# Layer norm bias on ScalarE, a new order of the feed-forward steps, and a rebuilt preparation of the recurrence

## The edit

In the stack, the addition of the layer norm bias leaves VectorE (`normed`, with its link) and becomes a step `xb` of ScalarE, for which the `up` matmuls now wait. The order of the steps changes on all five engines. In the preparation, the weights arrive turned from the host in one DMA; keys and queries of 128 positions and both batches are made in one bank and copied in the order of the device memory; 16 stores replace 64; keys and queries come before values and betas. The key buffer holds the keys and queries of all positions at once. The inverse of beta is computed as 1 + exp(-z) with ScalarE's Exp, not with a reciprocal on VectorE. `v_neg`, `beta` and `betas` keep the position innermost, and signs move accordingly.

```diff
 PE_ORDER = [
     ("wo", 0, 0), ("turn_q", 0, 1), ("q", 0, 2), ("cent", 0, 0), ("turn_k", 0, 1), ("var", 0, 0), ("k", 0, 2),
-    ("score", 0, 1), ("turn_k", 1, 1), ("bc", 0, 0), ("turn_q", 1, 1), ("v", 0, 2), ("v", 1, 2),
-    ("score", 1, 1), ("k", 1, 2), ("pturn", 0, 1), ("up", 0, 0), ("pv", 0, 1), ("q", 1, 2), ("up", 1, 0),
+    ("score", 0, 1), ("turn_k", 1, 1), ("bc", 0, 0), ("turn_q", 1, 1), ("v", 0, 2), ("score", 1, 1),
+    ("v", 1, 2), ("up", 0, 0), ("k", 1, 2), ("pturn", 0, 1), ("up", 1, 0), ("pv", 0, 1), ("q", 1, 2),
     ("pturn", 1, 1), ("up", 2, 0), ("pv", 1, 1), ("down", 0, 0)]
 ACT_ORDER = [
-    ("xcopy", 0, 2), ("tout_q", 0, 1), ("sq_q", 0, 2), ("csq", 0, 0), ("tout_k", 0, 1), ("sq_k", 0, 2),
-    ("diag", 0, 0), ("tout_k", 1, 1), ("tout_q", 1, 1), ("exp", 0, 1), ("vout", 0, 2), ("vout", 1, 2),
-    ("sq_k", 1, 2), ("pout", 0, 1), ("exp", 1, 1), ("gelu", 0, 0), ("oout", 0, 1), ("sq_q", 1, 2),
-    ("pout", 1, 1), ("gelu", 2, 0), ("gelu", 1, 0), ("oout", 1, 1)]
+    ("oout", 1, 0), ("xcopy", 0, 2), ("tout_q", 0, 1), ("sq_q", 0, 2), ("csq", 0, 0), ("tout_k", 0, 1),
+    ("sq_k", 0, 2), ("diag", 0, 0), ("tout_k", 1, 1), ("tout_q", 1, 1), ("exp", 0, 1), ("xb", 0, 0),
+    ("vout", 0, 2), ("vout", 1, 2), ("sq_k", 1, 2), ("pout", 0, 1), ("exp", 1, 1), ("gelu", 0, 0),
+    ("oout", 0, 1), ("sq_q", 1, 2), ("pout", 1, 1), ("gelu", 1, 0), ("gelu", 2, 0)]
 DVE_ORDER = [
-    ("res", 0, 0), ("rot_q", 0, 2), ("sum_q", 0, 2), ("eps", 0, 0), ("rot_k", 0, 2), ("max", 0, 1),
+    ("res", 0, 0), ("rot_q", 0, 2), ("eps", 0, 0), ("sum_q", 0, 2), ("rot_k", 0, 2), ("max", 0, 1),
     ("xn", 0, 0), ("sum_k", 0, 2), ("prob", 0, 1), ("max", 1, 1), ("rot_k", 1, 2), ("prob", 1, 1), ("g", 0, 0),
-    ("sum_k", 1, 2), ("sum_q", 1, 2), ("g", 2, 0), ("g", 1, 0), ("chain", 0, 2), ("rot_q", 1, 2),
+    ("sum_k", 1, 2), ("sum_q", 1, 2), ("g", 1, 0), ("g", 2, 0), ("chain", 0, 2), ("rot_q", 1, 2),
     ("xres", 0, 0)]
 POOL_ORDER = [
-    ("nrm_q", 0, 1), ("nrm_k", 0, 1), ("rtab", 0, 2), ("nrm_k", 1, 1), ("add_q", 1, 1), ("pow", 0, 0),
-    ("nrm_q", 1, 1), ("add_k", 0, 2), ("add_q", 0, 2), ("add_k", 1, 2)]
+    ("add_k", 0, 1), ("add_q", 0, 1), ("add_k", 1, 1), ("rtab", 0, 2), ("nrm_q", 0, 1), ("nrm_k", 0, 1),
+    ("nrm_k", 1, 1), ("add_q", 1, 1), ("pow", 0, 0), ("nrm_q", 1, 1)]
 SP_ORDER = [
-    ("save", 0, 1), ("win", 0, 1), ("win", 1, 1), ("save", 1, 2)]
+    ("win", 0, 1), ("save", 0, 2), ("win", 1, 1), ("save", 1, 2)]
...
-LINKS = {"chain": 12, "max": 1, "prob": 2, "xn": 1}
+LINKS = {"chain": 12, "max": 1, "prob": 2}
...
-        v_neg = rec([P, T, GR])
-        beta = rec([P, T, GR])
-        beta_inv = rec([P, T, GR])
+        v_neg = rec([P, GR, T])
+        beta = rec([P, GR, T])
+        beta_exp = rec([P, GR, T])
         beta_bias = rec([P, RG])
+        beta_bias_neg = rec([P, RG])
...
-        w_raw = prep([P, 11, P])
-        xT = prep([P, SLOTS * P])
+        kq = prep([P, POS, 2, P // RN, GR, RN])
         xpT = prep([P, SLOTS * P])
-        kq = prep([P, SLOTS // 2, 2, RH * RN])
-        ksq = prep([P, SLOTS // 2, RH * RN])
-        knorm = prep([P, SLOTS // 2 * RH])
-        nt_r = prep([P, 3, SLOTS // 2 * RH])
+        knorm = prep([P, POS * RH * B])
+        nt_r = prep([P, 3, POS * RH * B])
+        early = carver(prep.at[0])
+        xT = early([P, SLOTS * P])
+        ksq = prep([P, POS // 2 * RH * B, RN])
...
-                for hf in range(2):
-                    sp.wait_ge(kn_ready, hf + 1)
-                    for n in range(SLOTS // 2):
-                        slot = hf * (SLOTS // 2) + n
-                        ps, b = slot // B, slot % B
-                        for a in range(2):
-                            for g in range(RG):
-                                sp.dma_start(kq_dram[a, :, ps * P:(ps + 1) * P, b * RG + g, :].rearrange("h t j -> t h j"),
-                                             kq[:, n, a, g * P:(g + 1) * P].rearrange("t (h j) -> t h j", j=RN)
-                                             ).then_inc(kq_stored, 16)
+                def store(a, ps):
+                    sp.dma_start(kq_dram[a, :, ps * P:(ps + 1) * P].rearrange("h t g j -> t h (g j)"),
+                                 kq[:, ps, a].rearrange("t h g j -> t h (g j)")).then_inc(kq_stored if ps else kq_first, 16)
+                for ps in range(POS):
+                    sp.wait_ge(piece_out, PIECE[3] + ps + 1)
+                    store(1, ps)
+                for ps in range(POS):
+                    sp.wait_ge(kn_ready, ps + 1)
+                    store(0, ps)
...
-                    pool.tensor_copy(betas[:, hb, 0, :, :], beta[:, at, :]).then_inc(betas_ready, 1)
-                    pool.tensor_copy(betas[:, hb, 1, :, :], beta_inv[:, at, :]).then_inc(betas_ready, 1)
+                    pool.tensor_copy(betas[:, hb, 0, :, :], beta[:, :, at]).then_inc(betas_ready, 1)
+                    pool.tensor_copy(betas[:, hb, 1, :, :], beta_exp[:, :, at]).then_inc(betas_ready, 1)
...
-                await_(pe, "xn", 0, ph, i)
+                await_(pe, "xb", 0, ph, i)
...
-                pe.wait_ge(in_r, 16 * R_DMAS)
                 def piece(u, emit):
-                    if u >= 2:
-                        pe.wait_ge(piece_out, u - 1)
-                    emit(ring[u % 2]).then_inc(piece_full, 1)
-                def turned(srcs):
+                    if u >= RINGS:
+                        pe.wait_ge(piece_out, u - RINGS + 1)
+                    emit(ring[u % RINGS]).then_inc(piece_full, 1)
+                def turned(n):
                     def emit(bank):
-                        for j, src in enumerate(srcs):
-                            ins = pe.transpose(bank[:, j * P:(j + 1) * P], src, ident[:, :])
+                        for j in range(4):
+                            ins = pe.transpose(bank[:, j * P:(j + 1) * P], x_tok[:, 4 * n + j, :], ident[:, :])
                         return ins
                     return emit
+                def keyed(ps, first):
+                    def emit(bank):
+                        for b in range(B):
+                            slot = ps * B + b
+                            ins = pe.matmul(bank[:, b * RG * P:(b + 1) * RG * P], xpT[:, slot * P:(slot + 1) * P],
+                                            w_t[:, first:first + RG, :].rearrange("p w m -> p (w m)"), start=True, stop=True)
+                        return ins
+                    return emit
                 for n in range(N_PIECES[0]):
-                    piece(n, turned([w_raw[:, j, :] for j in range(4 * n, min(4 * n + 4, 11))]))
-                pe.wait_ge(x_normed, 2 * SLOTS)
+                    pe.wait_ge(x_normed, SLOTS + 4 * n + 4)
+                    piece(n, turned(n))
+                pe.wait_ge(in_r, 16 * R_DMAS)
                 for n in range(N_PIECES[1]):
-                    piece(PIECE[1] + n, turned([x_tok[:, j, :] for j in range(4 * n, 4 * n + 4)]))
-                pe.wait_ge(piece_out, PIECE[2])
-                for n in range(N_PIECES[2]):
-                    piece(PIECE[2] + n, lambda bank: pe.matmul(
+                    pe.wait_ge(piece_out, n + 1)
+                    piece(PIECE[1] + n, lambda bank: pe.matmul(
                         bank[:, :], w_t[:, 0, :], xT[:, n * BANK:(n + 1) * BANK], start=True, stop=True))
-                pe.wait_ge(piece_out, PIECE[3])
-                for j, first in ((3, 5), (4, 7)):
-                    for n in range(N_PIECES[j]):
-                        g, c = n // (SLOTS // 4), n % (SLOTS // 4)
-                        piece(PIECE[j] + n, lambda bank: pe.matmul(
-                            bank[:, :], w_t[:, first + g, :], xpT[:, c * BANK:(c + 1) * BANK], start=True, stop=True))
-                for n in range(N_PIECES[5]):
-                    piece(PIECE[5] + n, lambda bank: pe.matmul(
-                        bank[:, :], xpT[:, n * P:(n + 1) * P], w_t[:, 1:5, :].rearrange("p w m -> p (w m)"),
-                        start=True, stop=True))
+                for a, first in ((0, 1), (1, 3)):
+                    for ps in range(POS):
+                        pe.wait_ge(piece_out, PIECE[1] + ps // 2 + 1)
+                        piece(PIECE[2 + a] + ps, keyed(ps, first))
+                def chunk(k, first):
+                    g, c = k // (SLOTS // 4), k % (SLOTS // 4)
+                    return pe.matmul(banks[k], w_t[:, first + g, :], xpT[:, c * BANK:(c + 1) * BANK], start=True, stop=True)
+                order = [*range(RINGS, CHUNKS), *range(RINGS)]
+                for k in order:
+                    if k < RINGS:
+                        pe.wait_ge(piece_out, PIECE[4] - RINGS + k + 1)
+                    chunk(k, 5).then_inc(v_full, 1)
+                for k in order:
+                    pe.wait_ge(v_out, {4: 1, 5: 1, 6: 2, 7: 3, 0: 4, 1: 4, 2: 5, 3: 5}[k])
+                    chunk(k, 7).then_inc(beta_full, 1)
...
-                    pe.matmul(key_banks[k][:, :, RN], ident[:, :],
```

(161 more changed lines are left out.)

6 lines of the change are left out of this document (2 added, 4 removed).

## The computation

```python
x = x + 0.5 * ffn_ref(layernorm(x), ...)   # 6 layers, below
x = x + attn_ref(layernorm(x), ...)        # the recurrence, 1024 steps
x = x + 0.5 * ffn_ref(layernorm(x), ...)

# one layer of ffn_ref: 16 heads of 64, windows of 32 positions that also see the window before
q, k, v = split(shift_tokens(x) @ Wqkv)
q, k = rotary(l2norm(q) * qs), rotary(l2norm(k) * ksc)
x = local_attention(q, k, v) @ Wo + x
xn = (x - mean) / sqrt(var + 1e-05) * g + bln          # of shift_tokens(x)
a, gate = split(xn @ W1 + b1)
x = a * gelu(gate) @ W2 + b2 + x

# attn_ref: 8 heads, a 32x32 state S for each head and batch
xp = silu(x @ W_in.T)
k, v, q = xp @ W_k.T, xp @ W_v.T, xp @ W_q.T
beta = sigmoid(xp @ W_beta.T + b_beta)
for each position:
    kn = k / (norm(k) + 1e-06)
    S = tanh(beta * S + (v - S @ kn) outer kn)
    out = (S @ q) * silu(S @ q)
y = out @ W_out.T
```

## The kernel as it stood

| | |
|---|---|
| time, median of 3 | 5099.95 us (5098.02 to 5108.18) |
| profiled execution | 5096.78 us, span 5094.8 us |
| busy TensorE, VectorE, ScalarE, GpSimd | 4271.5, 4647.6, 3656.7, 2895.9 us |
| granted TensorE clock, mean | 0.843 of full speed |

### One profiled run, no edit

One profiled execution on the slowest core, in us unless ns is written; L12 is line 12 of the kernel. 1 busy time (PEld: TensorE's weight loads), 2 busy tenths in 40 slices (PEclk: granted clock), 3 DMA queues, 4 the chain that ended last, 5 costly groups with the idle time before them and its releaser, 6 DMA issues.

```text
span 5094.8 us, 200855 instructions
## 1 busy us (share of the span) xinstructions
PE 4271.5 (84%) x63995; PEld 2886.0 (57%) x63995; DVE 4647.6 (91%) x17778; ACT 3656.7 (72%) x8092; POOL 2895.9 (57%) x4321
## 2 busy tenths in 40 slices
PE   6999999999999836666666666579999999999998
PEld 4666666666666613333333333346666666666666
DVE  7999989998999849999999999869999899989998
ACT  4666666666666628999999999846666666666665
POOL 4555555555555406777777777635555455555454
PEclk9999999999999965555555555589999999999999
DMA  4333243333343221111111111133342433333432
GB/s 138 91 99 104 78 117 92 103 99 104 91 112 88 73 42 48 51 51 51 51 50 49 50 51 51 43 91 88 96 115 79 117 91 104 99 105 90 118 89 73
DMA packets 236247, 424.10 MB, mean 83 GB/s; under 512 B 66522, under 2 KB 89904, under 8 KB 234356
## 3 DMA queue, kind: packets, MB, share of 16 engines
q1 hardware_dynamic: 236148, 422.63, 30.1%
HBM read 313.20 MB, written 109.31 MB: 83 GB/s over the span
## 4 chain that ended last, share of the span: by engine, by line
DVE 37%; PE 13%; issue 10%; DVEq 2%; ACT 1%; POOL 0%; ACTq 0%; POOLq 0%
DVE arena L1131 17%; DVE arena L1138 6%; DVE arena L987 4%; PE psM L634 3%; PE psX L617 2%; DVE arena L1012 2%; DVE arena L995 2%; DVE arena L1019 2%; PE rings L556 2%; DVE arena L1021 2%; PE psM L669 1%; PE rings L567 1%; PE rings L599 1%; PE psM L660 1%; DVEq L1130 1%
## 5 line engine op out<-in xcount | busy, mean ns | idle before, releaser
L432 POOL TENSOR_TENSOR arena<-arena 128x512 f32<-128x512 f32 x796 | 993.9, 1278 | 847.0 <-DVE arena L987 838.5
L903 ACT ACTIVATE arena<-arena 128x32 f32<-128x32 f32 x4096 | 1318.9, 322 | 95.7 <-DVE arena L1138 72.2
L440 POOL TENSOR_TENSOR arena<-arena 128x1024 f32<-128x1024 f32 x392 | 742.1, 1904 | 768.5 <-DVE arena L960 768.2
L556 PE MATMUL rings<-wqkv,arena 128*128 (+1 forms) x2400 | 1158.8, 613 | 10.4 <-ACT xres L780 7.2
L987 DVE TENSOR_TENSOR arena<-rings,rope_tab 128x512 f32<-128x512 f32 x1600 | 992.5, 682 | 159.9 <-ACT arena L801 159.9
L780 ACT ACTIVATE arena<-rings 128x512 f32<-128x512 f32 x815 | 447.2, 599 | 606.2 <-PE rings L567 390.4
L801 ACT ACTIVATE arena<-rings 128x512 f32<-128x512 f32 x800 | 477.9, 597 | 354.0 <-PE rings L556 341.6
L717 PE MATMUL rings<-arena 4*128 (+1 forms) x516 | 313.3, 708 | 392.8 <-DVE arena L1138 359.0
L556 PEld LDWEIGHTS rings<-wqkv,arena 128*128 128x128 f32 x2400 | 416.6, 192 | 378.1 <-issue 353.5
L506 POOL TENSOR_TENSOR arena<-arena 128x128 f32<-128x128 f32 x1024 | 418.1, 429 | 158.6 <-ACT arena L903 146.0
L487 POOL TENSOR_TENSOR arena<-arena 128x256 f32<-128x256 f32 (+3 forms) x1024 | 459.3, 449 | 80.2
(11 more groups left out here) (130 smaller groups left out, 7455.4 us busy)
## 6 DMA issues: line engine op xcount, KB each, us to landing
arena<-v_dram SPq DMA_DIRECT2D x784, 256.0 KB, 4.5
v_dram<-v_al SPq DMA_DIRECT2D x198, 512.0 KB, 2.8
arena<-kq_dram SPq DMA_DIRECT2D x516, 128.0 KB, 2.5
wqkv<-in_ffn_Wqkv SPq DMA_DIRECT2D x13, 1536.0 KB
wo<-in_ffn_Wo SPq DMA_DIRECT2D x52, 128.0 KB
w<-in_ffn_W SPq DMA_DIRECT2D x13, 341.0 KB
kq_dram<-arena SPq DMA_DIRECT2D x64, 64.0 KB, 2.0
arena<-kq_dram SPq DMA_DIRECT2D x129, 16.0 KB
```

The source lines that it names most:

```text
L432: ins = pool.tensor_tensor(dst[:, :, a:a + h], dst[:, :, a:a + h], src[:, :, h - a:DH - a], ALU.add)
L440: pool.tensor_tensor(z, z, rn[:, at:at + HEADS].unsqueeze(2).broadcast_to([P, HEADS, DH]), ALU.mult).then_inc(done[f"nrm_{'qk'[t]}", b], 1)
L556: pe.matmul(bank if name != "v" else bank.rearrange("p (k d) -> p k d", d=DH), xs[:, b, :], w, start=True, stop=True).then_inc(done[name, ...
L903: act.activation(hist[:, s, g, 0:RN], arg[:, g, :], ACT.Tanh, scale=betas[:, s // BLOCK, 0, s % BLOCK, g:g + 1]).then_inc(state, 1)
```

## A guess before measuring

VectorE was taken to bound the recurrence, and the chain through VectorE the stack iterations until TensorE takes over; the preparation ran almost serially. 5100 - 75 (preparation) - 91 (stacks) = 4934 us, range 4890 to 4990.

## Timing with the edit

Faster: a run takes 2.4% less time than it did.

The kernel takes 4981.4 us (median of 4, 4977.87 to 4982.92), against 5101.94 us before on the same chip: a ratio of 0.9762, 95% interval 0.9745 to 0.9779, so 120.5 us less. Forecast were 4934 us, with 4890 to 4990 as the range.

What follows compares the result with a forecast made beforehand.

Steps and rivals of the forecast that it cites:

- the first term: Preparation before the recurrence: shrinks from 133.5 us to about 60 us, 75 us saved.
- the second: Stacks: the layer norm bias leaves VectorE's part of the loop, 0.95 us times 96 iterations, 91 us.
- The preparation: Almost serial stretch before the recurrence: 133.5 us becomes about 60 us, without the reciprocal and with fewer stores.
- ScalarE's wait for half of the stores: In the preparation: the 31.47 us before ScalarE can empty a bank again go, with 16 stores and one key buffer.
- The 15 us forecast for the stores: In the preparation: 16 stores at the same cost of an issue take about 15 us, against 59.53 us for 64.
- The reciprocal: In the preparation: its 25.75 us go, replaced by two short passes over the betas after ScalarE's Exp.
- The Exp of the betas: In the preparation: ScalarE runs it while keys are normalised and stored.
- the step that failed: Stacks: moving the 1.19 us bias off VectorE gains 0.95 us in each of 96 iterations, 91 us.
- the midpoint: Stack iteration: 0.95 us taken as the gain, between TensorE's idle 0.71 us and the bias's 1.19 us.
- a lower bound everywhere: Stack iteration: TensorE takes over as the limit only after a gain of at least 0.71 us, its idle time.
- a way to end slower: Stack: Exp and Gelu table switches and GpSimd's order hold TensorE 1.3 us more per iteration, 5150 us; slower had chance 0.03.
- The recurrence: The 1024 steps keep the same instructions on VectorE, which bound them; no change in time was counted.

## Review

### Why the time fell by 120 us, and not by 166 us

The time fell mainly because the preparation of the recurrence became 81.7 us shorter (134.54 to 52.80 us, to the first VectorE instruction of the recurrence). The two stacks became about 44 us shorter (22.45 and 21.6 us), and the recurrence gave 11.5 us back. This makes 114.3 us between the profiled executions; the medians differ by 120.5 us. The forecast of 4934 us added up two terms, 75 us for the preparation and 91 us for the stacks. The direction was right and 4981.4 us lie in the range, 8.6 us below its upper end; the first term was about right in size and the second twice too large.

- **The preparation: right in its size, but not in all its parts.** It was said to shrink from 133.5 to about 60 us, because the reciprocal (25.75 us) and ScalarE's wait for half of the stores (31.47 us) go and the stores need a quarter of their issues. It took 52.80 us, and with the new preparation alone, and the stacks as before, the kernel took 5029.26 us, 72.1 us less: near the 81.7 us less what the recurrence gives back. That is the main cause of the measured outcome.
- **The parts of the preparation: not all as forecast.** The 15 us forecast for the stores came near the measured 16.99 us by luck: the forecast took all 59.53 us before as the cost of 64 issues, but 22.9 us of them were a pause for the second half of the keys, so that a store took 0.57 us and not 0.93 us; each new store, of four times the bytes, took 0.75 to 0.80 us, and 4.6 us of the 16.99 us are a pause. The reciprocal ran beside the second half of the stores and outlasted them by only 12.1 us (1906.01 to 1918.08). And 37.0 us of the 81.7 us lie ahead of the first store, which begins 24.9 us after the start and not 61.9 us; no term of the forecast stood for that. Values and betas, with 19.7 us of matmuls and copies (1807.04 to 1826.73), no longer stand ahead of the keys there; what each part of the new order is worth wasn't tested. The Exp of the betas, which was to run while keys are normalised and stored, ran behind the last store (1807.37 to 1812.95).
- **The stacks: the step that failed.** A stack runs 48 iterations, one for each tile of 128 positions and layer. The layer norm bias, 1.19 us in VectorE's part of the loop, was taken to bring 0.95 us in each of 96 iterations, midway between TensorE's idle 0.71 us and the 1.19 us: 91 us. The traces show 0.45 us in ordinary iterations of the odd layers (the first, third and fifth: 34.30 to 33.85 us) and 0.25 us in those of the even ones, for which the program has a second copy of the loop. The 80 ordinary iterations, the very first one 3.6 us longer than before, give 23.5 us in all. Another 21.1 us come from the 14 longer iterations, nearly all where one layer ends and the next begins (38.9 to 37.4 us in the mean). The forecast counted these like the others and had no reason for 1.5 us at each, so most of that part was luck. The direction of the argument was right, as TensorE does take over: with the bias on ScalarE and the old orders of steps, an iteration of the odd layers is TensorE's 33.28 us of work and almost nothing else (33.57 us). That gain of 0.73 us is close to the 0.71 us that the forecast took as the least; TensorE was already busy for 33.29 of 34.30 us, so 1.19 us were out of reach. What was wrong is the midpoint, and above all to take 0.71 us as a lower bound everywhere: this supposed that nothing but VectorE's own work made TensorE wait.
- **Where the rest of the 1.2 us went.** VectorE's freed time became waits for ScalarE. In odd layers, the new order puts the matmuls of k of the second batch behind more of TensorE's work, and VectorE waits 0.72 us for ScalarE's squares of k; with the old orders this wait is gone, and those layers take 33.57 us. In even layers, VectorE waits 0.92 us for ScalarE's first exp, which has a table load of 1.28 us ahead of it, and TensorE then waits 0.50 us for VectorE; in the kernel before, the bias ran on VectorE in that time and hid the load. The old orders don't help there (34.08 us), and the 0.50 us are the difference from the odd layers. This is read from the waits: no run moved the load. The forecast named the tables, but only as a way to end slower, not as a bound on the gain.
- **The table load itself.** A switch cost 1.29 us in this trace, from the start of the load (4253.73) to the exp (4255.02). The Trainium skill, "ScalarE: Activation LUTs", section "What ACT_TABLE_LOAD costs", has about 1283 ns for the load, with which the trace agrees, and about 1380 ns of drain with it, which the trace doesn't show; the measurement decides. The two copies of the loop load the exp table at different instructions, in odd layers where ScalarE is idle for another 0.37 us behind the load (from 4030.41). The Trainium skill, "ScalarE activation tables: per-element evaluation and per-set limits", section "Table sets in the compiler and the runtime", says that the back end of the compiler places the loads per block; the trace fits that.
- **The orders: worth nothing clear beside the bias.** With the bias on ScalarE, the old orders take 4985.7 us and the new ones 4981.4 us, with intervals that overlap. The new ones lose 0.28 us in iterations of odd layers and gain about 1.1 us at each turn of a layer (38.5 to 37.5 us, one profile of each). Why the turns are shorter wasn't tested. With the bias on VectorE the new orders are worth 21.5 us (5029.3 to 5007.8 us), again with iterations as before (34.28 us) and shorter turns.
- **The recurrence: said to stay as it was, and it didn't.** VectorE's arithmetic is the same, but each round of 8 steps takes 0.09 us longer, at the turn of its loop. The shorter preparation counts 19 linked instructions ahead of the loop instead of 35; read from the code, thresholds of two counters then coincide, and the trace has 16 register instructions fewer on VectorE in a round. Adding 16 to the counter ahead of the loop restored 10.70 us and took 12.0 us off the kernel (4969.4 us). It was the start value of a counter, and neither the new layout of betas and values nor another engine, as these stayed the same.
- **What limits an iteration now.** Nothing alone: with the four sums of squares taken over half of each head, 1.95 us less of VectorE's busy time, the iteration of odd layers stays at 33.86 us; with half of the output projection left out, 1.5 us less of TensorE's, it loses only 0.18 us, and TensorE waits 1.33 us for GpSimd's normalised q instead (one execution of each). In odd layers, TensorE's work, the way over ScalarE's exp, and the way over the norms close within half a microsecond of each other.

### What to carry to other kernels

In a pipelined loop, work that leaves a busy engine is worth at most the way to the next limit, and the next limit is often not the one engine that is seen to wait: look on the freed engine for the releasers that its work now hides, a table load or another engine's late result, and price each copy of the loop, and its turns, by itself. Before a price is taken from a merged row, look whether the row holds a pause: here 64 stores in 59.53 us were two bursts of 18 us. A serial stretch was easier to forecast from its rows than the pipelined one here, but what overlaps in it has to be followed too. After a change ahead of a hot loop, compare the loop's period too, even when not one of its instructions on data changed.

### What the runs showed of the hardware

The turn of VectorE's loop in the recurrence depended on its register code. With 68 register instructions in a round, the next delta started 0.37 us after the last argument; with 52 it started after 0.46 us, and the 12 us that this costs in the whole loop came back with the 16 instructions. The records of the three traces narrow down where. In the mean, from the start of the loop's branch to the next delta it takes 0.40 us in the kernel before, and 0.39 us in the changed kernel and with its counter shifted. But the branch itself starts 0.07 us behind the last argument in the changed kernel, and 0.04 and 0.02 us ahead of it in the other two. The slower loop also has two waits for semaphores as instructions of their own in each round, and the other two loops have none. So fewer register instructions were slower, by a branch that came later; whether these separate waits delay it stays open.

The bias pass on VectorE took a median of 1205 ns, but 412 ns at best, for 128x256. The one that started at 4049.04 and took 1.21 us ran while GpSimd executed a sum of rotated keys (4048.82 to 4050.10). The Trainium skill, "SBUF — State Buffer", section "Who interferes with whom", says that such a VectorE instruction in its two-port mode can be blocked until a GpSimd instruction ends. The trace fits that, and no run here took GpSimd away. On ScalarE the same addition takes 494 ns in the mean.
